# A fused layer of gated recurrence, attention and experts: most plain f32 products in four column tiles, a new order on every engine, sixteen places for probabilities

## The chip, the core and the metric

One core of a Trainium2 chip runs the whole program. Its engines, TensorE (PE, with weight loads PEld shown apart), VectorE (DVE), ScalarE (ACT), GpSimd (POOL) and SyncE (SP, which here only starts DMAs), each run their own list of instructions in order and meet through semaphores. The metric is the time of one execution in microseconds (us).

## The reference

32 sequences of 256 tokens with 128 features go through two residual blocks. In the first the kernel needs only the gate and the constant part, since the reference's scan starts from zero and multiplies the state by itself at each step, so it stays zero:

```python
x = x + _L0_attn_ref(_layernorm(x), ...)   # x_inner = x @ W_in + b_in; g = silu(x_inner @ W_g + b_g)
                                           # out = (y * g) @ W_out + b_out; _ln(x + out, norm_w, norm_b)
xn = layer_norm(x, g1, b1)                 # second block: attention, 16 heads of 8
q, k, v = xn @ Wq, xn @ Wk, xn @ Wv
attn = softmax(q k^T / sqrt(8)); o = attn @ v
x = x + o @ Wo
xf = layer_norm(x, g2, b2)                 # then 8 experts of 64 hidden, the best two of a token
topv, topi = top_k(xf @ Wg, 2); cw = one_hot(topi) * softmax(topv)
moe = sum_e cw_e * (relu(xf @ W1_e) @ W2_e)
return x + moe                             # inside a residual around the layer norm, all f32
```

## The kernel before

The tokens of one sequence make a batch, in two halves of 128 rows (`TT` = 2). Weights are folded once in the head of the program. A batch then passes through some forty steps, and every engine has a hand-written list of such steps in three parts: `head`, `slot` and `tail`. `slot(at)` runs 27 times, and `at(k)` is the batch k places after the slot's own, so that seven batches are in work at a time: batch +4 in its first layer norm and gate, +3 at queries and keys, +1 at the maxima, 0 at the exponentials, -1 at the attention's output, -2 and -3 at the experts. An engine's list is the order in which it works; nothing is scheduled at run time. A step waits with `wait_ge` on counters of other steps.

TensorE's steps, with the lines of the profile:

- `scores_to_reduce` (L1958) and `scores_to_weigh` (L1975): bf16 products of stacks of 62 or 64 rows, eight of each a batch (`PAIRS`). The first fills bank_m, from which VectorE takes maxima (`maxima`, L1375, 1.22 us), the second bank_s, from which ScalarE takes exponentials into `probs` (`exponential`, L925, 1.02 us). Both banks hold one step.
- `weigh` (L2014): probabilities times values, four a batch, f32, already in four tiles of 32 columns: each tile of the array holds its own weights and writes its own 32 partitions of the bank.
- f32 products with the whole array of 128 columns: `gate_inner` (L2072), `inner_out` (L2082), `queries_keys` (L2103), `value_rows` (L2117), `attended` (L2049), `gate_rows` (L2138), `expert_hidden` (L2153; its second half, j0 = 2, is already in tiles of 32), and `expert_out` (L2175).
- transposes by the identity: `turn_L`, `turn_third`, `turn_on`, `turn_fourth` (L2130), `turn_weighed` (L2030), and of 16 columns `turn_max` (L1996) and `turn_mix` (L2162).
- `keep_warm(n)`: n products of the identity into a spare part of bank_s, results unused, in head and tail.

The profile shows a full f32 product as two matmuls, here called passes; so a group of eight matmuls for `expert_out` is four products of 128 columns.

The stacks of queries and keys (`stack_high`, `stack_mid`, `stack_low`, L364) are 12 DMAs a batch, each started by SP; SP also moves the maxima (`shift`, L400), loads x (`next_x`), and takes the experts' mixing weights to DRAM and back, spread over the partitions (`mix_down`, `mix_up`). GpSimd then multiplies the hidden values by them (`mixed`, L749) for `expert_out`. `places` fills `v_one`, in which the values stand between zeros and ones, on GpSimd in the head.

## Time and profile before

| | us |
|---|---|
| median of 3 runs | 679.59 |
| lowest to highest | 678.74 to 680.94 |
| profiled execution | 678.66 |
| its span | 676.9 |
| TensorE busy | 654.1 |
| VectorE, ScalarE, GpSimd busy | 561.6, 555.5, 532.7 |

The profiled execution lies within the runs' spread; its span is 1.8 us shorter than its time. A matmul's start is recorded, while its end is modelled and overlaps the next one's start, so the distance from one group's start to the next group's start is what a group costs. Idle time on an engine that nobody waits for costs nothing. A row of a timeline joins neighbours of one kind: "x8" is eight matmuls.

### The profile page before, as it was taken

The numbers are of one execution on the slowest core, as the hardware profiler recorded it, in microseconds if no ns is written. First come the engines' busy times: TensorE is split into PE (matmuls) and PEld (weight loads), VectorE is DVE, ScalarE is ACT, GpSimd is POOL, SyncE is SP. The second block draws the span as 40 slices with busy tenths as digits, with TensorE's granted clock in tenths as the row PEclk, the third lists the DMA queues.
The fourth block names the chain that finished last, engine by engine and source line by source line (L and its number), as shares of the span: only waits on it lengthen the run. The fifth ranks groups of instructions, "written<-read, shape, count | busy, mean of one in ns | idle before, by whom it ended". The sixth has DMA issues, their size and how long they took to land.

```text
span 676.9 us, 21268 instructions
## 1 busy us (share of the span) xinstructions
PE 654.1 (97%) x6978; PEld 440.7 (65%) x6978; DVE 561.6 (83%) x1658; ACT 555.5 (82%) x1153; POOL 532.7 (79%) x882
## 2 busy tenths in 40 slices
PE   7899899999999999999999999999999999999887
PEld 7886465666666666666666666666666666555466
DVE  5538789989998889988999888998899989878642
ACT  1155899999999999999999999999999999877731
POOL 6798787888888888888888898888888889741323
PEclk9899999999999999999999999999999999999999
DMA  4022233232333433423233343343333343322122
GB/s 106 16 55 58 60 77 88 71 92 67 95 88 97 96 78 92 96 72 95 70 88 89 96 97 85 85 97 87 80 73 83 88 97 88 78 77 66 42 74 53
DMA packets 98350, 54.02 MB, mean 80 GB/s; under 512 B 13761, under 2 KB 98241, under 8 KB 98241
## 3 DMA queue, kind: packets, MB, share of 16 engines
q1 hardware_dynamic: 98240, 52.67, 31.8%
q8 instruction: 56, 0.92, 0.6%
q14 instruction: 54, 0.43, 0.2%
HBM read 22.49 MB, written 4.46 MB: 40 GB/s over the span
## 4 chain that ended last, share of the span: by engine, by line
PE 86%; DVE 4%; SPq 3%; issue 2%; POOL 2%; ACT 2%; DMA 2%; POOLq 0%; ACTq 0%; DVEq 0%
PE bank_o L2014 18%; PE bank_s L1975 10%; PE bank_m L1958 10%; PE bank_d L2175 9%; PE bank_d L2153 8%; PE bank_a L2082 4%; PE bank_a L2103 4%; PE bank_a L2072 4%; PE bank_c L2030 3%; PE bank_c L2049 3%; SPq L364 2%; PE bank_d L2138 2%; PE bank_c L2117 2%; PE bank_c L1996 2%; PE bank_s L1905 2%
## 5 line engine op out<-in xcount | busy, mean ns | idle before, releaser
L1375 DVE TENSOR_REDUCE neg_max<-bank_m 128x4 f32<-128x1024 f32 x256 | 311.8, 1218 | 45.9 <-PE bank_m L1958 37.9
L925 ACT ACTIVATE probs<-bank_s 128x1024 f32<-128x1024 f32 x256 | 262.0, 1023 | 21.7 <-PE bank_s L1975 20.6
L2014 PE MATMUL bank_o<-probs,v_one 128*32 128x256 f32 x2048 | 136.8, 385 | 0.0
L749 POOL TENSOR_TENSOR hidw<-hid,mix_wide 128x512 f32<-128x512 f32 x64 | 80.3, 1273 | 31.0 <-DMA mix_wide<-mix_dram 31.0
L1958 PE MATMUL bank_m<-k_stack,q_stack 62*128 62x256 bf16 x1024 | 99.4, 272 | 4.4 <-DVE neg_max L1375 3.6
L1975 PE MATMUL bank_s<-q_stack,k_stack 64*128 64x256 bf16 x1024 | 99.6, 272 | 2.9 <-ACT probs L925 2.7
L2014 PEld LDWEIGHTS bank_o<-probs,v_one 128*32 128x32 f32 x2048 | 53.5, 109 | 45.9 <-issue 19.7
L2175 PE MATMUL bank_d<-w,hidw 128*128 128x128 f32 x512 | 70.3, 281 | 2.1 <-POOL hidw L749 1.5
L2175 PEld LDWEIGHTS bank_d<-w,hidw 128*128 128x128 f32 x512 | 63.8, 191 | 10.5 <-issue 7.2
L2153 PE MATMUL bank_d<-n4T,w_1s 128*32 128x256 f32 (+1 forms) x640 | 66.9, 381 | 0.8 <-ACT hid L1067 0.7
L1958 PEld LDWEIGHTS bank_m<-k_stack,q_stack 62*128 62x128 bf16 x1024 | 38.4, 94 | 37.7 <-issue 12.4
L1975 PEld LDWEIGHTS bank_s<-q_stack,k_stack 64*128 64x128 bf16 x1024 | 37.0, 94 | 34.9 <-issue 21.4
L1067 ACT ACTIVATE hid<-bank_d,b 128x256 f32<-128x256 f32 x128 | 52.8, 465 | 4.4 <-PE bank_d L2153 4.4
L626 POOL TENSOR_SCALAR a<-r,mv,rstd 128x128 f32<-128x128 f32 x64 | 50.7, 796 | 3.4
L2153 PEld LDWEIGHTS bank_d<-n4T,w_1s 128*32 128x32 f32 (+1 forms) x640 | 37.9, 126 | 14.4 <-ACT hid L1067 1.3
L1905 PE MATMUL bank_s<-ident 128*128 128x128 f32 x322 | 44.4, 289 | 1.8 <-POOL iota_e L530 1.8
L719 POOL TENSOR_SCALAR ve<-mv 128x2 f32<-128x2 f32 x32 | 7.2, 226 | 48.5 <-DVE mv L1367 48.4
L699 POOL TENSOR_TENSOR parts<-rest,parts 128x512 bf16<-128x512 f32 x32 | 37.0, 1157 | 9.8 <-ACT parts L1050 9.8
L1905 PEld LDWEIGHTS bank_s<-ident 128*128 128x128 f32 x322 | 41.8, 204 | 3.6 <-POOL iota_e L530 1.8
L983 ACT ACTIVATE L<-xin,shift,rstd 128x128 f32<-128x128 f32 x64 | 27.8, 483 | 17.7 <-POOL shift L569 17.7
L690 POOL TENSOR_TENSOR rest<-qk,parts 128x512 f32<-128x512 f32 x32 | 37.1, 1161 | 2.5 <-ACT parts L1042 2.5
L1367 DVE BATCH_NORM_AGGREGATE mv<-stats 128x2 f32<-128x6 f32 x256 | 38.4, 171 | 0.2 <-issue 0.2
(130 smaller groups left out, 1355.9 us busy)
## 6 DMA issues: line engine op xcount, KB each, us to landing
mix_wide<-mix_dram SPq DMA_DIRECT2D x64, 256.0 KB, 4.0
q_stack<-parts SPq DMA_DIRECT2D x192, 64.0 KB, 2.3
k_stack<-parts SPq DMA_DIRECT2D x192, 64.0 KB, 2.1
xin<-in_L_attn_x_dram SPq DMA_DIRECT2D x32, 128.0 KB, 2.1
out_dram<-ob SPq DMA_DIRECT2D x32, 128.0 KB, 2.2
q_stack<-max_hi SPq DMA_DIRECT2D x64, 4.0 KB
q_stack<-max_lo SPq DMA_DIRECT2D x64, 4.0 KB
w<-in_L_ffn_W_dram SPq DMA_DIRECT2D x2, 256.0 KB, 3.2
```

Of the source, the lines that this page charges most:

```text
L626: eng.tensor_scalar(a[:, t, :], r[:, b.turnof(2), t, :], mv2[:, t, 0:1], rstd2[:, t:t + 1], ALU.subtract, ALU.mult).then_inc(a_ok.sem, 1)
L749: eng.tensor_tensor(hidw[:, :, ts], hid[:, b.turnof(2), :, ts], mix_wide[:, :, ts], ALU.mult)\
L925: eng.activation(probs[:, 2 * j % P_RING:2 * j % P_RING + 2, :, :].rearrange("p e t n -> p (e t n)"), bank_s[:, :], ACT.Exp).then_inc(p_ok ...
L1067: eng.activation(hid[:, b.turnof(2), j, :], bank_d[:, (j - j0) * N:(j - j0 + 1) * N], ACT.Relu, bias=b_1[:, j:j + 1]).then_inc(h_ok.sem, 1)
L1367: eng.bn_aggr(mv[:, t, :], st[:, t, :]).then_inc(ok.sem, 1)
L1375: eng.tensor_reduce(neg_max[:, b.turnof(2), j // 4, :, j % 4, :], bank_m[:, :].rearrange("p (g t n) -> p g t n", g=2, t=TT), AX_X, ALU.max ...
L1905: eng.matmul(bank_s[:, 512:512 + P], ident[:, :], ident[:, :], start=True, stop=True)
L1958: ins = eng.matmul(bank_m[:, (TT * g + t) * N:(TT * g + t + 1) * N], q_stack[k][rows, j, t * P:(t + 1) * P], k_stack[k][rows, j, :], start ...
L1975: ins = eng.matmul(bank_s[:, (TT * g + t) * N:(TT * g + t + 1) * N], k_stack[k][rows, PAIR_ORDER[j], t * P:(t + 1) * P], q_stack[k][rows, ...
L2014: ins = eng.matmul(bank_o[32 * j:32 * (j + 1), u * N:(u + 1) * N], v_one[:, k, t, PAIRS * rows + PAIR_ORDER[at], :], probs[:, (2 * at + ro ...
L2153: ins = eng.matmul(bank_d[c:c + wide, (j - j0) * N:(j - j0 + 1) * N], w_1s[:, j * P + c:j * P + c + wide], n4T[:, b.turnof(2), :], start=T ...
L2175: ins = eng.matmul(bank_d[:, t * D:(t + 1) * D], hidw[:, j, t * P:(t + 1) * P], w_2[:, j, :], start=(j == 0), stop=(j == HB - 1))
```

## The change

Four parts, all in one edit.

1. `attended`, `inner_out`, `queries_keys`, `value_rows` and `expert_out` are cut like this, from one product of 128 columns into four of 32, each writing its own 32 partitions. The sums are the same. `gate_inner`, `gate_rows`, the first half of `expert_hidden` and all transposes stay whole.

```diff
-                ins = eng.matmul(bank_d[:, t * D:(t + 1) * D], hidw[:, j, t * P:(t + 1) * P],
-                                 w_2[:, j, :], start=(j == 0), stop=(j == HB - 1))
+                for c in range(0, P, wide):
+                    ins = eng.matmul(bank_d[c:c + wide, t * D:(t + 1) * D], hidw[:, j, t * P + c:t * P + c + wide],
+                                     w_2[:, j, :], start=(j == 0), stop=(j == HB - 1))
```

2. Every list is written in another order. `turn_mix(b)` moves behind `expert_out(b - 1)` and waits for its result; `turn_fourth` no longer does:

```diff
@@ turn_fourth
-                if b.past(2):
-                    eng.wait_ge(ob_ok.sem, ob_ok.at(b.ago(2)))
-                elif b.past(1):
+                if b.past(1):
                     eng.wait_ge(mwT_ok.sem, mwT_ok.at(b.ago(1)))
@@ turn_mix
+                if b.past(1):
+                    eng.wait_ge(ob_ok.sem, ob_ok.at(b.ago(1)))
@@ expert_out
-                        eng.wait_ge(mwT_ok.sem, mwT_ok.at(b.ago(-1)))
+                        eng.wait_ge(h_ok.sem, h_ok.at(b.ago(-1)))
@@ VectorE, stats_first (and the same in stats_second, stats_third, stats_fourth)
+                if b.past(1):
+                    eng.wait_ge(mv1_ok.sem, mv1_ok.at(b.ago(1)))
```

3. `P_RING`, the places for weighed probabilities, is 16 in place of 8.

4. Head and tail: ScalarE starts the six key transfers of batch 0 (`keys_up`), `places` fills one batch's part of `v_one` at a time, other counts of `keep_warm`, and the last batch's mixing weights are spread by TensorE into bank_m and multiplied by VectorE, with no trip to DRAM:

```diff
-P_RING = 8
+TWO_QUEUES = 1
+P_RING = 16
@@ stack_up, on SP
-                        if pair[which] == part:
+                        if pair[which] == part and not (which and b.n < TWO_QUEUES):
@@ ScalarE
+            def keys_up(b, part):
+                ...
+                for t, pair in enumerate(TERMS):
+                    if pair[1] == part:
+                        eng.dma_start(k_stack[b.turnof(4)][t:P:LACE, :, :], parts[:, part, 1, :])\
+                           .then_inc(stacked[b.turnof(2)].sem, 16)
@@ GpSimd
+            def places(k):
+                eng.memset(v_one[:, k, :, :, :], 0.0).then_inc(s_zero, 1)
@@ VectorE
+            def mixed_here(b, t):
+                ...
+                eng.wait_ge(s_spread, t + 1)
+                ts = slice(t * P, (t + 1) * P)
+                eng.tensor_tensor(hidw[:, :, ts], hid[:, b.turnof(2), :, ts],
+                                  bank_m[:, t * 512:(t + 1) * 512].rearrange("p (j n) -> p j n", j=HB), ALU.mult)\
+                   .then_inc(hw_ok.sem, 1)
@@ TensorE
+            def spread(b, t):
+                ...
+                for j in range(HB):
+                    ins = eng.matmul(bank_m[:, t * 512 + j * P:t * 512 + (j + 1) * P], select[:, j, t, :], mix_wT[:, :],
+                                     start=True, stop=True)
+                ins.then_inc(s_spread, 1)
```

How the new order stands, at three places. On TensorE, in the second half of a slot (bank_o is weigh, w,hidw expert_out, nT queries_keys or value_rows), before:

```order
L2014 MATMUL bank_o<-probs,v_one 32x256 x8
L2162 MATMUL bank_d<-ident,mix_w 16x128
L2103 MATMUL bank_a<-nT,w_qkvs 128x256 x2
L2175 MATMUL bank_d<-w,hidw 128x128 x4
L1958 MATMUL bank_m<-k_stack,q_stack 128x256 x4
L1975 MATMUL bank_s<-q_stack,k_stack 128x256 x4
L2175 MATMUL bank_d<-w,hidw 128x128 x4
L2117 MATMUL bank_c<-w_qkvs,nT 128x128 x2
L1975 MATMUL bank_s<-q_stack,k_stack 128x256 x4
L1958 MATMUL bank_m<-k_stack,q_stack 128x256 x4
L2014 MATMUL bank_o<-probs,v_one 32x256 x8
```

and now:

```order
L2235 MATMUL bank_d<-w,hidw 32x128 x16
L2149 MATMUL bank_a<-nT,w_qkvs 32x256 x8
L2018 MATMUL bank_s<-q_stack,k_stack 128x256 x4
L2001 MATMUL bank_m<-k_stack,q_stack 128x256 x4
L2235 MATMUL bank_d<-w,hidw 32x128 x16
L2165 MATMUL bank_c<-w_qkvs,nT 32x128 x8
L2057 MATMUL bank_o<-probs,v_one 32x256 x8
L2018 MATMUL bank_s<-q_stack,k_stack 128x256 x4
L2001 MATMUL bank_m<-k_stack,q_stack 128x256 x4
L2209 MATMUL bank_d<-ident,mix_w 16x128
L2057 MATMUL bank_o<-probs,v_one 32x256 x8
```

expert_out now stands ahead of queries_keys, one weigh follows value_rows directly, and turn_mix has moved behind the next scores. On ScalarE, the stretch from LT_copy (L990 now, L992 before) to exponential 5, before:

```order
L992 ACTIVATE LT<-bank_a 128x256
L1050 ACTIVATE parts<-rest 128x512
L1067 ACTIVATE hid<-bank_d,b 128x256 x2
L1087 ACTIVATE x_kept<-x 128x256
L962 ACTIVATE onT<-bank_c 128x256
L1003 ACTIVATE th<-bank_a,b_z_half 128x256 x2
L925 ACTIVATE probs<-bank_s 128x1024
L1078 ACTIVATE L<-x,shift,rstd 128x128 x2
L925 ACTIVATE probs<-bank_s 128x1024
L1096 ACTIVATE e_gap<-gap 128x2
L971 ACTIVATE n<-x,shift,rstd 128x128 x2
L925 ACTIVATE probs<-bank_s 128x1024
```

and now:

```order
L1048 ACTIVATE parts<-rest 128x512
L923 ACTIVATE probs<-bank_s 128x1024
L1065 ACTIVATE hid<-bank_d,b 128x256 x2
L1001 ACTIVATE th<-bank_a,b_z_half 128x256 x2
L923 ACTIVATE probs<-bank_s 128x1024
L1107 ACTIVATE e_gap<-gap 128x2
L1085 ACTIVATE x_kept<-x 128x256
L960 ACTIVATE onT<-bank_c 128x256
L1076 ACTIVATE L<-x,shift,rstd 128x128 x2
L923 ACTIVATE probs<-bank_s 128x1024
L1065 ACTIVATE hid<-bank_d,b 128x256 x2
L969 ACTIVATE n<-x,shift,rstd 128x128 x2
```

Both halves of hidden (L1065) now come before centred_third (L969), and exponential 2 ahead of them. On SP in the head, the start of the stacks of batches 0 and 1, before:

```order
L364 DMA q_stack<-parts 16x8x256
L364 DMA k_stack<-parts 16x8x256
L364 DMA q_stack<-parts 16x8x256
L364 DMA k_stack<-parts 16x8x256
L364 DMA q_stack<-parts 16x8x256
L364 DMA k_stack<-parts 16x8x256 x2
```

and now:

```order
L368 DMA q_stack<-parts 16x8x256 x7
L368 DMA k_stack<-parts 16x8x256
L368 DMA q_stack<-parts 16x8x256
L368 DMA k_stack<-parts 16x8x256
L368 DMA q_stack<-parts 16x8x256
```

The keys of batch 0 have gone from SP's queue to ScalarE's, so that seven transfers of queries stand in a row.

## Rows read from the trace of the kernel before

**Rows 1.** The page, parts 1 and 4: busy time, and the chain by engine.

```profile
PE 654.1 (97%) x6978; PEld 440.7 (65%) x6978; DVE 561.6 (83%) x1658; ACT 555.5 (82%) x1153; POOL 532.7 (79%) x882
...
PE 86%; DVE 4%; SPq 3%; issue 2%; POOL 2%; ACT 2%; DMA 2%; POOLq 0%; ACTq 0%; DVEq 0%
```

**Rows 2.** Stretches: span, then busy us (instructions) by engine; PEclk, DMA share, GB/s.

```profile
302.65:321.42 18.77, 18.69 (x208) 12.41 (x208) 17.00 (x52) 17.21 (x37) 16.62 (x28) 1.00 0.43 108
```

**Rows 3.** Timeline of TensorE, one slot: start us, us, engine, line, op, names, shapes.

```profile
302.65 0.63 PE L2030 MATMUL bank_c<-ident,oT 128*128 128x128 f32 x4
...
307.09 1.07 PE L2014 MATMUL bank_o<-probs,v_one 128*32 128x256 f32 x16
307.98 1.05 PE L2153 MATMUL bank_d<-n4T,w_1s 128*32 128x256 f32 x16
308.96 0.39 PE L1958 MATMUL bank_m<-k_stack,q_stack 62*128 62x256 bf16 x4
...
309.50 0.71 PE L2049 MATMUL bank_c<-w_o,onT 128*128 128x128 f32 x4
310.05 1.06 PE L2082 MATMUL bank_a<-w_outs,gT 128*128 128x128 f32 x8
311.04 0.39 PE L1958 MATMUL bank_m<-k_stack,q_stack 62*128 62x256 bf16 x4
...
314.82 1.03 PE L2103 MATMUL bank_a<-nT,w_qkvs 128*128 128x256 f32 x4
315.68 1.05 PE L2175 MATMUL bank_d<-w,hidw 128*128 128x128 f32 x8
316.67 0.39 PE L1958 MATMUL bank_m<-k_stack,q_stack 62*128 62x256 bf16 x4
316.90 0.38 PE L1975 MATMUL bank_s<-q_stack,k_stack 64*128 64x256 bf16 x4
317.21 1.16 PE L2175 MATMUL bank_d<-w,hidw 128*128 128x128 f32 x8
318.21 0.61 PE L2117 MATMUL bank_c<-w_qkvs,nT 128*128 128x128 f32 x4
318.75 0.39 PE L1975 MATMUL bank_s<-q_stack,k_stack 64*128 64x256 bf16 x4
...
321.42 0.63 PE L2030 MATMUL bank_c<-ident,oT 128*128 128x128 f32 x4
```

**Rows 4.** Timeline of the weight loads under way at 311.82 to 311.83 us.

```profile
311.79 0.15 PEld L2014 LDWEIGHTS bank_o<-probs,v_one 128*32 128x32 f32 x7
```

**Rows 5.** By line, 76 to 78 us: TensorE's sequencer at waits of weigh, then scores_to_weigh.

```profile
L2009 PEldq EVENT_SEMAPHORE  x1: 51/51/51, 76.9 to 76.9; - x1
...
L1971 PEldq EVENT_SEMAPHORE  x1: 51/51/51, 77.3 to 77.3; - x1
```

**Rows 6.** Timeline of ScalarE, same slot; in brackets the idle time before.

```profile
317.32 1.02 ACT L925 ACTIVATE probs<-bank_s 128x1024 f32<-128x1024 f32 x1 [0.43 <-PE bank_s L1975]
```

**Rows 7.** Head: timeline of GpSimd, then the chain, then the timeline of TensorE.

```profile
12.00 3.51 POOL L535 MEMSET v_one<- 128x4096 f32 x1
...
45.04 2.06 DMA q_stack<-parts
...
76.92 0.39 PE L1958 MATMUL bank_m<-k_stack,q_stack 62*128 62x256 bf16 x4 [0.52 <-DMA q_stack<-parts]
...
94.50 0.40 PE L1975 MATMUL bank_s<-q_stack,k_stack 64*128 64x256 bf16 x4
```

**Rows 8.** The chain at the end of the tail: start us, us, what.

```profile
664.03 0.28 ACT mix_wT L1012
664.33 1.34 DMA mix_dram<-mix_wT
...
666.32 4.00 DMA mix_wide<-mix_dram
...
674.18 0.42 DVE ob L1609
```

More of the change, by code:

```diff
@@ L1155, in head @@
-                exponential(Batch(1), 0)
-                weighed_copy(Batch(0), 1)
-                exponential(Batch(1), 1)
-                max_high(Batch(1), 1)
-                part_high(Batch(3))
-                LT_copy(Batch(5))
-                exponential(Batch(1), 2)
-                keep(Batch(3))
-                part_mid(Batch(3))
-                onT_copy(Batch(0))
-                tangents(Batch(5))
-                exponential(Batch(1), 3)
-                scaled_third(Batch(3))
@@ new lines, in head @@
+                nT_copy(Batch(3))
+                exponential(Batch(0), 7)
+                biased_qk(Batch(3))
+                values(Batch(3))
+                part_high(Batch(3))
+                max_high(Batch(1), 1)
+                exponential(Batch(1), 0)
+                centred_first(Batch(5))
+                weighed_copy(Batch(0), 1)
+                keep(Batch(2))
+                exponential(Batch(1), 1)
+            def slot(at):
+                LT_copy(at(3))
+                part_mid(at(1))
+                exponential(at(-1), 2)
+                hidden(at(-3), 0)
+                tangents(at(3))
+                exponential(at(-1), 3)
+                gap_power(at(-3))
+                keep(at(1))
+                onT_copy(at(-2))
+                scaled_third(at(1))
+                exponential(at(-1), 4)
@@ L1190, in slot @@
-                LT_copy(at(4))
-                part_mid(at(2))
-                hidden(at(-2), 0)
-                keep(at(2))
-                onT_copy(at(-1))
-                tangents(at(4))
-                exponential(at(0), 3)
-                scaled_third(at(2))
-                exponential(at(0), 4)
-                gap_power(at(-2))
-                centred_third(at(3))
-                exponential(at(0), 5)
-                weighed_copy(at(0), 0)
-                max_high(at(1), 0)
-            def tail():
+            def tail():
+                keep(Batch(30))
+                exponential(Batch(28), 2)
+                hidden(Batch(26), 0)
+                exponential(Batch(28), 3)
+                onT_copy(Batch(27))
+                gap_power(Batch(26))
+                part_mid(Batch(30))
@@ L1488, in stats_fourth @@
                 eng.wait_ge(x2_ok.sem, x2_ok.at(b))
+                if b.past(1):
+                    eng.wait_ge(mv4_ok.sem, mv4_ok.at(b.ago(1)))
                 for t in range(TT):
@@ L2102, in queries_keys @@
                 for w in range(2):
-                    ins = eng.matmul(bank_a[:, w * N:(w + 1) * N], w_qkvs[:, w, :], nT[:, :], start=True, stop=True)
+                    for c in range(0, P, 32):
+                        ins = eng.matmul(bank_a[c:c + 32, w * N:(w + 1) * N], w_qkvs[:, w, c:c + 32], nT[:, :],
+                                         start=True, stop=True)
                 ins.then_inc(qk_up.sem, 1)
@@ L2395, in tail @@
+                scores_to_reduce(Batch(31), 7)
+                scores_to_weigh(Batch(30), 7)
                 turn_mix(Batch(28))
                 weigh(Batch(30), 2)
-                scores_to_reduce(Batch(31), 7)
-                scores_to_weigh(Batch(30), 7)
-                expert_out(Batch(27), 0)
-                expert_out(Batch(27), 1)
                 scores_to_weigh(Batch(31), 0)
+                turn_fourth(Batch(29))
+                weigh(Batch(30), 3)
+                gate_rows(Batch(29))
@@ L2412, in tail @@
-                weigh(Batch(31), 0)
+                expert_hidden(Batch(29), 2)
                 scores_to_weigh(Batch(31), 4)
+                weigh(Batch(31), 1)
                 attended(Batch(30))
-                expert_hidden(Batch(29), 2)
                 scores_to_weigh(Batch(31), 5)
-                weigh(Batch(31), 1)
+                expert_out(Batch(28), 0)
+                expert_out(Batch(28), 1)
+                scores_to_weigh(Batch(31), 6)
                 turn_mix(Batch(29))
-                scores_to_weigh(Batch(31), 6)
```

839 lines of the change are left out of this document (435 added, 404 removed).

## The prediction

> **What bounds the kernel now.** The page comes first: TensorE is busy for 97% of the span and carries 86% of the chain that ended last [rows 1]. The view by stretches shows why: in one turn of the loop, from 302.65 to 321.42 us, TensorE works 18.69 of 18.77 us at full granted clock, while VectorE works 17.00, ScalarE 17.21 and GpSimd 16.62 us [rows 2]. The transposes of turn_weighed stand at 302.65 and again at 321.42 [rows 3], so a slot is 18.77 us, and 27 slots make 507 of the 676.9 us. The rest is a head (the first slot begins with scores_to_weigh(2, 0), at 94.50 [rows 7]) and a tail of some 76 us. A busy TensorE is not a TensorE at its peak, so the slot has to be read from the starts of its blocks.
>
> **What a block costs.** Each f32 product runs as two passes. I read four numbers (us) from differences of starts [rows 3]. queries_keys, four passes of 256 columns, takes 0.86: 0.215 a pass. expert_out(…, 0), eight passes of 128 columns ending in scores, takes 0.99, and value_rows, four passes ending in scores, 0.54: a 128-column pass is 0.1125, an exit into scores 0.09. expert_out(…, 1) begins behind scores and goes on into value_rows, 1.00: entering whole-array f32 work costs 0.10, a weight load with nothing in front of it. In four tiles of 32 columns, weigh before expert_hidden(…, 2) takes 0.89 and expert_hidden(…, 2), left for scores, 0.98: with rounds of four tiles at the same 0.215, entry costs 0.03 and exit 0.12. So a round of four tiles takes as long as one whole pass, and what tiles save is the entry (32 columns to load in place of 128) and the small excess of a 128-column pass over half a 256-column one (0.1125 against 0.108).
>
> **Part 1, the products.** Tiled, a 128-column round should take 0.109. No row shows one, so this is the step with most risk. attended with inner_out was 0.55 + 0.99 = 1.54; it becomes 0.03 + 12 x 0.109 + 0.09 = 1.43. queries_keys and the first expert_out were 1.85 and stay 0.90 + 0.95 = 1.85, since the old pair entered f32 work free, from a transpose. The second expert_out was 1.00 and becomes 0.90; value_rows 0.54 becomes 0.44, with weigh behind it in the same mode (1.00 becomes 0.98). Sum: -0.33 a slot.
>
> **Part 2, the order.** expert_hidden(…, 0) now stands behind scores and pays an entry of 0.10 that gate_inner no longer pays; turn_L and turn_on now leave for scores, turn_third no longer enters from tiles. Repricing the untiled blocks from their starts gives +0.06. The sixteen blocks of scores take 4.55 us of the slot, with some waits in it; an unhindered pair takes 0.54 (308.96 to 309.50, 316.67 to 317.21 [rows 3]), eight pairs 4.34. If the new order waits nowhere, that is -0.21, and the slot becomes 18.77 - 0.33 + 0.06 - 0.21 = 18.29.
>
> It will wait somewhere: ScalarE has 17.21 us of work for 18.29. I walked its new slot with the durations in the trace (an exponential can start 0.42 us behind its scores, 316.90 to 317.32 [rows 3, 6], and takes 1.02). From LT_copy on ScalarE runs without a pause through three exponentials, both halves of hidden, tangents, keep, onT_copy, scaled_third and centred_third; exponential 5 ends about 13.4 us into the slot, and scores_to_weigh 6, which needs its bank, would be due at 13.26. gate_rows behind n4T_copy is as tight. I add 0.17: slot 18.45. VectorE, walked in the same way, keeps ahead of each reduction by 0.1 us or more; its new waits on mv of the batch before are met a slot earlier, at most 4 x 0.05 us (the duration of a semaphore instruction [rows 5]) inside 1.8 us of idle. GpSimd's second mixed now follows epsilon_second and ends 0.35 us before expert_out needs it. The turned mixing weights leave a slot later and have 9 of 12 us before mixed. On SP, stack_high now queues behind mix_up, but its stack is read over 10 us after it lands. Sixteen places for probabilities take no time themselves: no exponential of the old slot waited for weigh. Steady part: 27 x (18.77 - 18.45) = **-8.6**, between 0 and -13.
>
> **Part 3, the head.** GpSimd filled v_one for 3.51 us ahead of the first sigmoid [rows 7]; four smaller fills spread over the head free about 1.5 us. SP issued twelve stack transfers for batch 0 one after the other, the last at 45.04, landed 2.06 later [rows 7]; ScalarE now issues the six for keys (on an engine mostly idle then), and the last to land is set by part_low: about 43.8 in place of 47.1. Later the gain shrinks, since VectorE's reductions set the pace; scores of batch 2, which waited 0.5 us for their stack until 76.92 [rows 7], start near 74, and fewer blocks lie between them and the first slot. **-4.5**, between -1 and -8. The 35 fillers ahead of inner_out(0), 70 passes of 0.112, are 7.8 us and could themselves end late; they eat the early part of this gain.
>
> **Part 4, the tail.** The last batch's weights went to DRAM (1.34) and back (4.00), through GpSimd, before the last expert_out; VectorE's last sum came at 674.18 [rows 8]. Now TensorE spreads them: eight products, some 1.9 us, then VectorE multiplies and two expert_outs follow, about 5 us from the copy at 664.03 to the last sum in place of 10.2. Against that, turn_mix(31) must now wait for batch 30's result, which still goes by DRAM, some 2 us. Net -3.5, and -1 for the tiled products before: **-4.5**.
>
> **Sum.** 678.66 (the profiled execution, span 676.9) - 8.6 - 4.5 - 4.5 = 661.1; the median of the runs shown is 0.9 higher, so I say 661.5, own range 656 to 667.
>
> **Rivals.** (a) *ScalarE or VectorE holds the slot near 18.77*: 17.2 of 18.3 us leaves little room for a misplaced wait. Only head and tail gain: 670. (b) *No wait at all*: slot 18.29, -13, head -6, tail -6: 654. (c) *Slower: tiled 128-column rounds are bound by issue, not by columns.* A round then needs eight instructions in 0.109 us, where today's tiled rounds spread them over 0.215. Break-even: 27 x 32 rounds eat the 17.6 us when each takes 0.020 us more, 0.129, or 32 ns for a matmul with its load. The densest stretch, weigh and expert_hidden, runs 32 matmuls in 1.87 us [rows 3], 58 ns each; were that a limit, a round took 0.234, a slot 4.0 us more, the kernel about 770. Against it: seven loads for tiles have started within 0.04 us of the first [rows 4], and the sequencer, freed from a wait at 76.9, passed a whole weigh (16 matmuls with loads) and stood at the next wait at 77.3 [rows 5], some 25 ns for each. I take 0.08 for a limit beyond break-even, at 700 typically. (d) *Slower: a tile's load doesn't hide behind the other tiles' matmuls.* Each round then shows its 0.03 us, 32 x 0.025 = 0.8 a slot: 661.5 + 21.6 = 683. Today's rounds speak against it: with the same loss they would take 0.24, not 0.215. 0.04. (e) *Gains eaten up elsewhere*, within 0.3%: 679.
>
> The Trainium skill ("TensorE: Matmul & The Clock Gate", Part 3, The mechanism) says that LDWEIGHTS overlap in-flight MATMULs only when their row groups differ, and all four tiles here share their rows; by that rule (d) holds. The 0.89 us of weigh disagrees with it. The same page (Part 1) gives 62 ns for a MATMUL where the sequencer's microcode issues it, and about 25 ns as the floor otherwise: by the first, (c) comes near 780, by the second four tiles need 0.100 us and 661.5 stands. The sequencer's interval here bears out the second.
>
> **Chances.** Forecast 0.45, (a) 0.21, (b) 0.15, (c) 0.08, (d) 0.04, (e) 0.07. The range reaches from below (b) to past (a): 650 to 676. Faster by over 0.3% (about what a measurement can tell from no change) 0.81, within it 0.07, slower 0.12.
>
> **What would show it.** turn_weighed's starts 18.3 to 18.5 us apart; expert_out, now sixteen matmuls, 0.90 from start to start; the waits named by ScalarE in front of scores_to_weigh 6. First scores_to_weigh of the loop near 90; a last sum 5 us behind the last mix_wT. A round of 0.125 or more, or slots of 18.7 with idle TensorE, would make me wrong, and each says by which rival.

## The result

| | before | after |
|---|---|---|
| median of the runs, us | 680.27 (678.74 to 682.21) | 688.69 (687.28 to 689.05) |
| ratio, 95% interval | | 1.0125 (1.010 to 1.015) |
| span of the profiled execution | 676.9 | 685.5 |

The forecast was 661.5, in a range of 650 to 676. The changed kernel is 1.25% slower. Part 1 of its page, and the chain by engine:

```profile
PE 649.9 (95%) x10420; PEld 422.9 (62%) x10420; DVE 584.3 (85%) x1662; ACT 547.3 (80%) x1153; POOL 528.7 (77%) x883
...
PE 49%; DVE 19%; issue 15%; ACT 7%; POOL 4%; SPq 3%; DMA 3%; ACTq 0%; DVEq 0%; POOLq 0%
```

Against [rows 1], TensorE's work fell by 4 us. VectorE's grew by 23 us, though it had only four instructions more, and its share of the chain rose from 4% to 19%. Two turns of the loop, in the columns of [rows 2]:

```profile
284.64:303.84 19.20, 18.54 (x316) 11.95 (x316) 18.09 (x52) 16.89 (x37) 16.24 (x28) 1.00 0.33 87
323.03:341.48 18.45, 18.39 (x316) 11.92 (x316) 17.04 (x52) 16.82 (x37) 16.33 (x28) 1.00 0.36 90
```

The second took 18.45 us, the forecast's number. The first, and nearly all others, took 19.2: the same 52 instructions of VectorE were busy for 1.05 us more, and TensorE stood still for 0.66 us. The waits of TensorE from 115 to 580 us have one row in all:

```profile
engine line waited for: us in total, times, longest us
PE bank_m L2001 <- DVE neg_max L1389: 13.5, 22, 1.2
```

So scores_to_reduce waits for a reduction. In the long turn VectorE's timeline and GpSimd's show why (L1581 is gap, the difference of the two top scores of each row, 128x2):

```profile
287.71 0.23 DVE L1565 MAX8 top<-gate 128x8 f32<-128x8 f32 x2
287.85 0.47 DVE L1377 BATCH_NORM_STATS2 stats<-x 128x6 f32<-128x128 f32 x2
288.24 1.85 DVE L1581 TENSOR_TENSOR gap<-top 128x2 f32<-128x2 f32 x1
...
290.44 1.19 DVE L1389 TENSOR_REDUCE neg_max<-bank_m 128x4 f32<-128x1024 f32 x1
```

```profile
287.50 1.15 POOL L699 TENSOR_TENSOR parts<-rest,parts 128x512 bf16<-128x512 f32 x1
288.62 0.71 POOL L593 TENSOR_TENSOR Lb<-L,b_out_r 128x256 f32<-128x256 f32 x1
289.31 0.77 POOL L601 TENSOR_SCALAR sg<-th 128x256 f32<-128x256 f32 x2
290.60 0.23 POOL L658 TENSOR_SCALAR ve<-mv 128x2 f32<-128x2 f32 x1 [0.52 <-DVE mv L1381]
```

A subtraction of two numbers a partition took 1.85 us. It began inside GpSimd's part_low (L699) and ended at 290.09, with the last of GpSimd's unbroken row of four instructions (289.31 + 0.77 = 290.08; the last row stands for two). In the turn of 18.45 us gap began at 326.62, took 0.41 and ended at 327.03, when GpSimd passed from part_low (325.86 + 1.15) to the next instruction. Whether it slips in at such a border is what makes a turn 18.45 or 19.2. Of the 32 gaps 26 took more than 0.35 us, and each of these ended within 0.04 us of the end of a GpSimd instruction. Over all batches:

```profile
L1581 DVE TENSOR_TENSOR gap<-top 128x2 f32<-128x2 f32 x32 | 44.5, 1392 | 0.1
```

Before, gap stood between the two gated products, where GpSimd was at two instructions of 0.2 us, and took 0.15:

```profile
308.74 0.15 DVE L1542 TENSOR_TENSOR gap<-top 128x2 f32<-128x2 f32 x1
```

```profile
308.57 0.22 POOL L658 TENSOR_SCALAR ve<-mv 128x2 f32<-128x2 f32 x1
308.87 0.19 POOL L659 TENSOR_SCALAR ve<-mv 128x2 f32<-128x2 f32 x1
```

The new order moved it up behind the tops, into an unbroken row of long GpSimd instructions, and reduction 3 stands behind it.

For the whole kernel I cut the profiled execution at the starts of scores_to_weigh(2, 0) and (28, 0). The experiments' rows are explained below.

| us | to (2, 0) | 26 slots | from (28, 0) on | span |
|---|---|---|---|---|
| before | 94.50 | 487.03 | 95.34 | 676.9 |
| after | 92.74 | 494.63 | 98.11 | 685.5 |
| gap_form | 92.48 | 478.14 | 98.67 | 669.3 |
| gap_form_again | 92.88 | 478.26 | 95.48 | 666.6 |
| form_whole | 93.62 | 488.28 | 93.34 | 675.2 |
| before_tiled | 95.06 | 489.14 | 94.82 | 679.0 |
| form_onequeue | 96.03 | 478.14 | 94.01 | 668.2 |
| form_turn | 93.64 | 478.23 | 95.68 | 667.5 |
| form_spread | 93.64 | 478.23 | 94.24 | 666.1 |

After against before: -1.8, +7.6, +2.8. All three terms of the forecast (-4.5, -8.6, -4.5) missed, the middle one by most; only the head's lies in the range given for it (-1 to -8). The outer columns scatter from one execution to the next: profiles with the new order on every engine in the head have the loop's start at 92.5 to 93.9 (form_onequeue apart), those with the old order at 94.5 to 96.0.

### The profile page after: what moved, and what is told of

Its sections match the earlier page's. It is cut to its first block, busy times and chain, and to the rows that moved or that the text cites. A ratio compares the mean times of both kernels' runs of the same rounds, so it can differ in the third digit from the quotient of the medians.

```text
span 685.5 us, 28274 instructions
## 1 busy us (share of the span) xinstructions
PE 649.9 (95%) x10420; PEld 422.9 (62%) x10420; DVE 584.3 (85%) x1662; ACT 547.3 (80%) x1153; POOL 528.7 (77%) x883
## 4 chain that ended last, share of the span: by engine, by line
PE 49%; DVE 19%; issue 15%; ACT 7%; POOL 4%; SPq 3%; DMA 3%; ACTq 0%; DVEq 0%; POOLq 0%
PE bank_d L2235 9%; DVE neg_max L1389 9%; PE bank_o L2057 9%; PE bank_s L2018 6%; PE bank_m L2001 6%; PE bank_a L2149 3%; DVE gap L1581 3%; PE bank_a L2127 3%; PE bank_s L1950 3%; SPq L368 2%; PE bank_c L2093 2%; ACT L L981 2%; PE bank_c L2165 2%; PE bank_d L2198 2%; DVE on L1488 1%
## 5 line engine op out<-in xcount | busy, mean ns | idle before, releaser
L2001 PE MATMUL bank_m<-k_stack,q_stack 62*128 62x256 bf16 x1024 | 99.5, 272 | 19.0 <-DVE neg_max L1389 17.3
L749 POOL TENSOR_TENSOR hidw<-hid,mix_wide 128x512 f32<-128x512 f32 x62 | 79.2, 1281 | 35.5 <-ACT hid L1065 25.1
L2057 PEld LDWEIGHTS bank_o<-probs,v_one 128*32 128x32 f32 x2048 | 55.9, 109 | 40.1 <-issue 14.4
L2235 PE MATMUL bank_d<-w,hidw 128*32 128x128 f32 x2048 | 70.4, 280 | 2.4 <-POOL hidw L749 2.4
L2198 PE MATMUL bank_d<-n4T,w_1s 128*32 128x256 f32 (+1 forms) x640 | 69.7, 385 | 0.3 <-ACT hid L1065 0.3
L2018 PEld LDWEIGHTS bank_s<-q_stack,k_stack 64*128 64x128 bf16 x1024 | 39.0, 95 | 46.4 <-issue 29.9
L2235 PEld LDWEIGHTS bank_d<-w,hidw 128*32 128x32 f32 x2048 | 53.6, 111 | 15.5 <-issue 11.8
L1065 ACT ACTIVATE hid<-bank_d,b 128x256 f32<-128x256 f32 x128 | 53.6, 475 | 3.1 <-PE bank_d L2198 3.1
L1031 ACT ACTIVATE qk<-bank_a,b_qk 128x256 f32<-128x256 f32 x64 | 26.8, 470 | 23.5 <-PE bank_a L2149 23.5
L1581 DVE TENSOR_TENSOR gap<-top 128x2 f32<-128x2 f32 x32 | 44.5, 1392 | 0.1
L1950 PE MATMUL bank_s<-ident 128*128 128x128 f32 x292 | 42.3, 292 | 1.8 <-POOL iota_e L533 1.8
L1950 PEld LDWEIGHTS bank_s<-ident 128*128 128x128 f32 x292 | 37.9, 202 | 6.0 <-issue 3.9
L699 POOL TENSOR_TENSOR parts<-rest,parts 128x512 bf16<-128x512 f32 x32 | 37.1, 1159 | 3.0 <-ACT parts L1048 3.0
```

The costliest lines, as they stand in the source:

```text
L749: eng.tensor_tensor(hidw[:, :, ts], hid[:, b.turnof(2), :, ts], mix_wide[:, :, ts], ALU.mult)\
L1065: eng.activation(hid[:, b.turnof(2), j, :], bank_d[:, (j - j0) * N:(j - j0 + 1) * N], ACT.Relu, bias=b_1[:, j:j + 1]).then_inc(h_ok.sem, 1)
L1581: eng.tensor_tensor(gap[:, :], top[:, :, 1], top[:, :, 0], ALU.subtract).then_inc(gap_ok.sem, 1)
L1950: eng.matmul(bank_s[:, 512:512 + P], ident[:, :], ident[:, :], start=True, stop=True)
L2001: ins = eng.matmul(bank_m[:, (TT * g + t) * N:(TT * g + t + 1) * N], q_stack[k][rows, j, t * P:(t + 1) * P], k_stack[k][rows, j, :], start ...
L2018: ins = eng.matmul(bank_s[:, (TT * g + t) * N:(TT * g + t + 1) * N], k_stack[k][rows, PAIR_ORDER[j], t * P:(t + 1) * P], q_stack[k][rows, ...
```

## Experiments

Theory G: gap is held by GpSimd, and that costs the steady part some 16 us. Theory V: VectorE is simply full in this order. The tail and the head are tried apart.

**gap_late** moves gap on VectorE from behind stats_third to behind reduction 3, and its users with it.

```diff
@@ VectorE, slot
                 stats_third(at(3))
-                gaps(at(-2))
...
                 maxima(at(1), 3)
+                gaps(at(-2))
                 tops_float(at(-2))
-                denominator(at(-2))
                 gated(at(4), 0)
                 gated(at(4), 1)
                 maxima(at(1), 4)
+                denominator(at(-2))
@@ ScalarE, slot
-                gap_power(at(-3))
                 keep(at(1))
                 onT_copy(at(-2))
                 scaled_third(at(1))
+                gap_power(at(-3))
```

> The changed kernel, with one VectorE instruction of the slot moved: the difference of the two top scores (gap, 128x2) goes from behind stats_third to behind reduction 3, the denominator behind reduction 4, and ScalarE's power of the gap behind scaled_third. Theory G (gap is held until GpSimd's running instructions end, 1.85 us in place of 0.15, and reduction 3 and with it the scores behind it come 0.6 us late): gap takes 0.2 us or less in every slot, each slot is 18.45 us as in the three slots of the changed kernel in which gap was short, 24 slots take 443 in place of 458 us, and the kernel about 674. Rival V (VectorE is simply full in this order, and whatever stands ahead of reduction 3 makes it late): the slot stays at 19.0 to 19.2, the kernel at 687 or more. Rival S (ScalarE, given the wait, holds the slot instead): 18.7 to 18.9, 679 to 682.

Measured: 688.21, ratio to before 1.013 (1.0113 to 1.0146); turns of 19.15. G's forecast of 18.45 and 674 missed, and by the time alone V had won. The rows of the two small instructions say otherwise (us of one in ns, min/median/max):

```profile
L1581 DVE TENSOR_TENSOR gap<-top x32: 140/152/332, 102.3 to 669.8; 128x2 f32<-128x2 f32 x32
```

```profile
L1595 DVE TENSOR_SCALAR denom<-e_gap x32: 152/1184/1235, 104.5 to 670.3; 128x2 f32<-128x2 f32 x32
```

and in one turn:

```profile
293.06 1.19 DVE L1595 TENSOR_SCALAR denom<-e_gap 128x2 f32<-128x2 f32 x1
```

```profile
292.94 1.27 POOL L749 TENSOR_TENSOR hidw<-hid,mix_wide 128x512 f32<-128x512 f32 x1
```

Gap is short again, as G said, and the denominator, which I had moved one reduction later, now fell into GpSimd's mixed (L749) and was held until that ended. The undoing carried the fault to the next instruction. TensorE still waited for reductions, 14.4 us in 23 waits between 115 and 580 us. That the denominator is what made them late is read from these rows; this run alone doesn't rule V out. So the place has to be checked for every small instruction that moves.

**gap_form** leaves every instruction in the place of the changed kernel and writes gap as two subtractions of a column.

```diff
-                eng.tensor_tensor(gap[:, :], top[:, :, 1], top[:, :, 0], ALU.subtract).then_inc(gap_ok.sem, 1)
+                for t in range(TT):
+                    ins = eng.tensor_scalar(gap[:, t:t + 1], top[:, t, 1:2], top[:, t, 0:1], None, ALU.subtract)
+                ins.then_inc(gap_ok.sem, 1)
```

> The changed kernel, with the order left as it is and gap written otherwise: two subtractions of a column (the second score's column, less the first as a scalar for each partition) in place of one instruction with two tensors. If the hold comes with two tensor operands in SBUF: two instructions of some 0.15 us each, slots of 18.45, kernel about 674. If every f32 instruction of VectorE from SBUF to SBUF is held (in the head a 128x2 of this kind took 3.35 us while GpSimd filled v_one): one of the two takes about 1.8 us, slots of 19.2, kernel about 689.

Measured: 670.03, ratio 0.988 (0.983 to 0.993). One line of arithmetic takes 17 to 19 us from the changed kernel: 18.7 between the medians, 17.3 when each is taken against the runs of before beside it (8.4 slower, 8.8 faster), 16.5 in the steady part of the profiles.

```profile
L1582 DVE TENSOR_SCALAR gap<-top x64: 192/202/215, 98.8 to 649.8; 128x1 f32<-128x1 f32 x64
```

```profile
259.79:278.24 18.45, 18.40 (x315) 11.91 (x315) 16.91 (x53) 16.81 (x37) 16.31 (x28) 1.00 0.37 89
```

Every turn of the loop now takes 18.45, with one more VectorE instruction in it. Theory V is out.

**gap_columns** keeps two tensors, with one column each.

```diff
-                eng.tensor_tensor(gap[:, :], top[:, :, 1], top[:, :, 0], ALU.subtract).then_inc(gap_ok.sem, 1)
+                for t in range(TT):
+                    ins = eng.tensor_tensor(gap[:, t:t + 1], top[:, t, 1:2], top[:, t, 0:1], ALU.subtract)
+                ins.then_inc(gap_ok.sem, 1)
```

> The changed kernel, gap as two instructions of one column (128x1) with two tensors each, in the same place. gap_form held the number of columns and the number of tensors down at once; gap_late showed a 128x2 with one tensor and a constant (denominator) held for 1.2 us under GpSimd's mixed. If two tensors in SBUF are enough for the hold: one of the two is held as before (about 1.8 us), slots of 19.2, kernel 689. If the hold takes more than one element a partition: two instructions of 0.15 to 0.2, slots of 18.45, kernel 670.

Measured: 691.83, ratio 1.0176 (1.0158 to 1.0194); turns of 19.28.

```profile
L1582 DVE TENSOR_TENSOR gap<-top x64: 138/160/2524, 99.6 to 670.4; 128x1 f32<-128x1 f32 x64
```

Two tensors in SBUF are enough, at one element a partition: the first of the two instructions is held, the second runs free. The denominator (one tensor and a constant, 128x2) was held too, a 128x1 with one tensor was not. What tells those two apart, the second column or the constant, wasn't tried.

**before_gap_early** puts the old kernel's gap where GpSimd's part_low has just begun.

```diff
                 tops(at(-2))
+                gaps(at(-2))
                 tops_at(at(-2), 0)
...
                 gated(at(4), 0)
-                gaps(at(-2))
                 gated(at(4), 1)
```

> The kernel before, with gap moved on VectorE from between the two gated products to right behind the tops, where GpSimd's part_low (1.16 us) has just begun. Theory G: gap takes 0.8 to 1.0 us in every slot in place of 0.15 and ends with GpSimd's instruction; reduction 3 sat idle for 0.50 us there, so the cover is short by 0.3 us and the kernel is 0 to 8 us slower. If gap's length in the changed kernel had another cause (its queue, a semaphore), it stays at 0.15 here and the kernel at 680.

Measured: 679.55, ratio 1.0015 (1.0003 to 1.0027); turns of 18.77.

```profile
L1542 DVE TENSOR_TENSOR gap<-top x32: 142/882/1129, 102.0 to 662.1; 128x2 f32<-128x2 f32 x32
```

The hold appears in the old kernel as forecast, and costs no more than 2 us in all: reduction 3 had been idle for 0.50 us there. A hold has a price only where the reduction behind it has no slack.

**before_tiled** cuts the five products into tiles and keeps the old order (the first hunk of the change, in all five).

> The kernel before with its whole order, and only the five products cut into four tiles of 32 columns. By the prices of the prediction's first part: about 0.33 us less work for TensorE in a slot, slots of 18.45 to 18.5 where nothing else waits, kernel about 8 us faster, 672. If in the old order VectorE's or ScalarE's work sets the pace once TensorE is faster, the slot stays above 18.65 and the gain is under 4 us. If tiles cost more than the rows say, slots above 18.77.

Measured: 681.98, ratio 1.0043 (1.0028 to 1.0058). The expected 18.45 to 18.5 and 672 missed. Undisturbed turns take 18.71: the tiles alone are worth 0.06. The starts of the blocks say where the rest stayed: attended with inner_out is 0.09 shorter and the second expert_out 0.10, but turn_mix ahead of queries_keys is some 0.09 longer (0.20 for 0.12, a change from a whole-array turn to tiles), queries_keys itself 0.03, and value_rows, left for scores as before, is no shorter (0.55 for 0.54). The disturbed turns, of 18.8 to 19.8 us, cost some 3.7 us in all, more than the tiles bring. In some of them scores wait for the transfer of the shift rows, which accounts for 2.6:

```profile
PE bank_s L1975 <- DMA q_stack<-max_lo: 2.6, 5, 0.9
```

**form_whole** is the counterpart: gap_form with the five products whole again, the new order alone.

> The kernel of gap_form with attended, inner_out, queries_keys, value_rows and expert_out as one product of 128 columns again: the new order alone. In the old order the tiles alone brought 0.06 us a slot (18.77 to 18.71), since each change between whole-array products and tiles costs 0.09 to 0.12. If tiles and order only pay together, a slot here is about 18.8 (0.11 more for attended and inner_out, 0.07 for queries_keys and the first expert_out, 0.10 for the second, 0.10 for value_rows, 0.02 for weigh behind it: 18.85) and the kernel 679 to 680. If the order is what brings the gain, slots stay at 18.45 to 18.55 and the kernel at 671 to 673.

Measured: 677.49, ratio 0.9968 (0.9953 to 0.9983); all turns 18.85, as worked out. Order alone costs the steady part 1.3 us, tiles alone 2.1, both together gain 8.9. They pay only together. In a turn the tiles are worth 0.40 in the new order (18.85 to 18.45) and 0.06 in the old; the new order puts tiled products next to each other, and so saves changes between tiles and whole-array work. The expectation priced these changes block by block and got the 18.85; no run tried them one by one.

**form_onequeue** sets `TWO_QUEUES = 0` in gap_form and drops ScalarE's three calls of keys_up.

> The kernel of gap_form with the six key transfers of batch 0 back on SP's queue. By the prediction's third part the stack of batch 0 is then complete 3 us later (first scores near 46.7 in place of 43.5), and less is lost by the start of the loop. If VectorE and SP's queue set the head behind that point, scores_to_weigh(2, 0) starts within 1 us of gap_form's 92.48; if the early stack is what carries the head's gain, at 94.5 or later.

Measured, in a single run of 670.06: the first scores at 46.98 (gap_form 43.47), scores_to_weigh(2, 0) at 96.03 (92.48). The second outcome holds. Six profiles with the same head as gap_form have 43.5 to 44.7 and 92.5 to 93.6, so the early stack is worth 2.3 to 3.5 us, and all of it arrives at the loop. Whether the rest of the new head won or lost anything can't be told: 96.03 stands beside 94.5 to 96.0 in three profiles with the old head.

**form_turn** is gap_form with the last turn of mixing weights taken ahead of expert_out(30).

```diff
@@ turn_mix
-                if b.past(1):
+                if b.past(1) and b.n + 1 < B:
                     eng.wait_ge(ob_ok.sem, ob_ok.at(b.ago(1)))
@@ expert_out
                         eng.wait_ge(h_ok.sem, h_ok.at(b.ago(-1)))
+                        if b.n + 2 == B:
+                            eng.wait_ge(mwT_ok.sem, mwT_ok.at(b.ago(-1)))
@@ TensorE, tail
+                turn_mix(Batch(31))
+                keep_warm(1)
+                spread(Batch(31), 0)
+                spread(Batch(31), 1)
                 expert_out(Batch(30), 0)
                 keep_warm(1)
                 expert_out(Batch(30), 1)
-                keep_warm(2)
-                turn_mix(Batch(31))
-                keep_warm(1)
-                spread(Batch(31), 0)
-                spread(Batch(31), 1)
+                keep_warm(3)
```

> The kernel of gap_form (the gap as two columns), and in the tail the turn of the last batch's mixing weights, and their spread by TensorE, moved ahead of expert_out(30); turn_mix(31) then no longer waits for result(30), and expert_out(30) waits for the copy of the turned weights in its place. In gap_form mix_w(31) was ready at 651.7 us and was turned at 660.6, behind result(30) at 660.0. Theory T (in the tail each turn of weights stands behind the result of the batch before, a chain of turn, DRAM and back, products, result of 12 to 14 us a batch): the last sum comes 3 us behind result(30) in place of 6.6, the kernel about 3.7 us faster than gap_form, 666.3. Rival: the spread now delays expert_out(30) by its 2 us and the gain is under 1.7 us.

The end of VectorE's timeline in the changed kernel (mix_w ready, results 30 and 31), then in form_turn:

```profile
669.40 0.18 DVE L1638 TENSOR_TENSOR mix_w<-pick 128x16 f32<-128x16 f32 x1
675.89 0.42 DVE L1648 TENSOR_TENSOR ob<-bank_d,x 128x256 f32<-128x256 f32 x1 [6.31 <-PE bank_d L2235]
678.38 1.48 DVE L1545 TENSOR_TENSOR hidw<-hid,bank_m 128x512 f32<-128x512 f32 x2 [2.06 <-PE bank_m L2219]
682.81 0.42 DVE L1648 TENSOR_TENSOR ob<-bank_d,x 128x256 f32<-128x256 f32 x1 [2.94 <-PE bank_d L2235]
```

```profile
652.94 0.18 DVE L1640 TENSOR_TENSOR mix_w<-pick 128x16 f32<-128x16 f32 x1
661.48 0.42 DVE L1650 TENSOR_TENSOR ob<-bank_d,x 128x256 f32<-128x256 f32 x1 [8.36 <-PE bank_d L2239]
661.82 1.28 DVE L1545 TENSOR_TENSOR hidw<-hid,bank_m 128x512 f32<-128x512 f32 x2
664.87 0.42 DVE L1650 TENSOR_TENSOR ob<-bank_d,x 128x256 f32<-128x256 f32 x1 [1.77 <-PE bank_d L2239]
```

Measured: 668.06, ratio 0.983 (0.9809 to 0.9852), clear of the same program as gap_form run again below (0.9862 to 0.9895). The last sum comes 3.4 us behind result 30 in place of 6.9 (6.6 in gap_form). But in both of these the last products ran partly at the lower granted clock; where gap_form's program kept 1.00 to its end (gap_form_again, form_ring8, form_onequeue) it took 5.25. So the wait is worth 1.9 us at full clock, not the 3.7 expected, and the medians give 2.0 (3 when each is taken against its own runs of before). The tail of this profile as a whole, 95.7, is no shorter than the 94.0 to 98.7 of gap_form's program.

**form_spread** goes on from form_turn: batch 30's weights are spread by TensorE too, without DRAM and without GpSimd.

```diff
@@ TensorE, tail (and spread(30, 1) behind expert_hidden(31, 0))
                 turn_fourth(Batch(31))
-                keep_warm(2)
+                spread(Batch(30), 0)
@@ VectorE, tail
                 mix_sum(Batch(31))
+                mixed_here(Batch(30), 0)
+                mixed_here(Batch(30), 1)
                 result(Batch(30))
@@ SP and GpSimd, tail
-                mix_down(Batch(30))
-                mix_up(Batch(30))
-                mixed(Batch(30), 0)
-                mixed(Batch(30), 1)
```

> The kernel of form_turn, with batch 30's mixing weights too spread by TensorE into bank_m and multiplied by VectorE, in place of the trip to DRAM and GpSimd's mixed: in form_turn the copy of its turned weights came at 647.9 us and the first hidw at 656.7, TensorE then stood idle and part of the last 7 us ran at half the granted clock. Theory T (turn, DRAM, back is the chain of the tail): expert_out(30) starts behind the last expert_hidden, some 3 us earlier, the clock stays at 1.00 to the end, and the last sum comes 10.5 to 12 us behind the last expert_hidden(31, 0), where form_turn took 14.1: 663 to 665. Rival (the last batch's own chain, gates to mixing weights, ends last whatever is done with batch 30): less than 1 us gained, 667 to 668.

Measured: 667.90, ratio 0.9821 (0.9795 to 0.9846), no different from form_turn. From expert_hidden(31, 0) to the last sum it took 10.9 us (652.51 to 663.43) where form_turn took 14.1 (650.75 to 664.87), as expected. But expert_hidden(31, 0) came 1.8 us later counted from scores_to_weigh(28, 0), and the tail as a whole is 1.4 shorter. Theory T has the size of the piece right; over half of it was lost ahead of it, and the runs' scatter hides the rest. The expected 663 to 665 missed.

**form_ring8** sets `P_RING = 8` in gap_form.

> The kernel of gap_form with 8 places for weighed probabilities in place of 16. If no exponential waits for a place, slots of 18.45 and 670, as gap_form. If the new order, in which weigh(…, 2) stands late, needs more than 8 places, exponentials wait for weigh and the slot is longer.

Measured: 670.85, ratio 0.9877 (0.9858 to 0.9897), turns of 18.45: sixteen places bring nothing here.

**gap_form_again** and **form_warm** (gap_form with `keep_warm(13)` in place of `keep_warm(5)` ahead of expert_out(30)) ask why equal tails differ in length.

> The kernel of gap_form once more, unchanged, beside form_warm on the same chip: slots of 18.45, 670. Its tail from scores_to_weigh(28, 0) to the end took 98.7 us in the profile of gap_form, 96.1 and 94.0 in those of form_ring8 and form_onequeue, whose tails are the same program. If the difference is how long the last batch's weights take to DRAM and back, and the clock that falls in a wait for them, the tail's length here goes with the time from mix_wT's copy to hidw of batch 30 (8.4 us at 98.7) and with the granted clock of the last 10 us.

> The kernel of gap_form with 8 more filler turns (16 matmuls, 1.8 us) ahead of expert_out(30, 0), where TensorE sat idle for 2.42 us and then ran at the lower granted clock (0.55 and 0.50 in two of the stretches of the last 12.5 us; expert_out(31) took 3.20 us there and 1.9 at full clock). If the idle time brings the clock down: 1.00 to the end, expert_out(31) 1.9 us, 1 to 3 us faster than gap_form where its clock falls. If not, the clock falls here too and nothing is gained.

Stretches of gap_form near its end, then its expert_out(30) and that of gap_form_again:

```profile
656.80:659.30 2.50, 2.50 (x46) 1.90 (x38) 0.00 (x0) 0.00 (x0) 0.58 (x1) 0.55 0.00 0
659.30:661.80 2.50, 2.37 (x27) 1.77 (x16) 0.42 (x1) 0.27 (x1) 0.00 (x0) 0.77 0.15 44
661.80:664.30 2.50, 2.50 (x43) 2.32 (x45) 1.38 (x2) 0.00 (x0) 0.00 (x0) 0.92 0.06 15
664.30:666.80 2.50, 2.27 (x44) 1.81 (x36) 0.18 (x1) 0.00 (x0) 0.00 (x0) 0.50 0.00 0
```

```profile
656.20 1.17 PE L2237 MATMUL bank_d<-w,hidw 128*32 128x128 f32 x32 [2.42 <-POOL hidw L749]
658.03 1.94 PE L2237 MATMUL bank_d<-w,hidw 128*32 128x128 f32 x32
```

```profile
656.11 1.08 PE L2237 MATMUL bank_d<-w,hidw 128*32 128x128 f32 x32 [1.83 <-POOL hidw L749]
657.54 1.08 PE L2237 MATMUL bank_d<-w,hidw 128*32 128x128 f32 x32
```

And a stretch near the end of form_turn:

```profile
660.00:662.50 2.50, 2.50 (x33) 2.03 (x26) 1.02 (x3) 0.00 (x0) 0.00 (x0) 0.50 0.02 7
```

Measured: gap_form_again 670.30, ratio 0.9879 (0.9862 to 0.9895), span 666.6, clock 1.00 to its end; form_warm 669.71, ratio 0.9868 (0.9853 to 0.9883). In gap_form TensorE stood idle for 2.42 us, and a microsecond into the next products the granted clock fell from 2.4 to 1.2 GHz (0.55, 0.50): the same 32 matmuls took 1.94 us in place of 1.08. In gap_form_again it had been idle for 1.83 us, in form_warm for 0.41, and the clock stayed at 1.00. That looks like a rule of idle time, but two other profiles speak against it. In the changed kernel the longest idle time near the end was 1.31 us, at 672, and the clock fell at 679 (0.74 and 0.58 in 678 to 683 us; its last 64 matmuls took 3.62 us where gap_form_again and form_warm took 1.95). In form_turn none was over 0.4 us between 641 and 659, and the clock fell at 659 all the same. So what brings it down stays open. Form_warm doesn't settle it either, since gap_form_again kept its clock without the added fillers.

The low clock is no rarity of one profile. Mean clock and time of the nine executions of gap_form's program go together: 668.4 us twice at 1.000, 669.0 to 670.3 at 0.996 to 0.997, 670.7 to 672.4 at 0.994 to 0.995, 675.1 at 0.992. So part of gap_form's tail of 98.7 us is the low clock, and four of the nine executions have a mean clock as low as its profile's; its span stands 2.7 us above that of the same program run again. The time from the copy of batch 30's weights to hidw, which the expectation named beside the clock, was 8.4 us in gap_form, and 6.7 to 7.8 in the three other profiles of this program with their tails of 94.0 to 96.1. The fillers gave a narrower spread (668.7 to 670.8, against 668.4 to 672.4) but no lower median that the intervals could tell.

## Why the prediction was wrong

**Part 1, the products: right.** In gap_form, start to start: attended and inner_out 1.45 (266.70 to 268.15; I said 1.43), the first expert_out 0.89 and queries_keys 0.98 (0.90 and 0.95), the second expert_out 0.89 (0.90), value_rows 0.44 and weigh behind it 0.98 (as said). The rows of one turn:

```profile
270.67 1.08 PE L2237 MATMUL bank_d<-w,hidw 128*32 128x128 f32 x32
271.56 1.05 PE L2151 MATMUL bank_a<-nT,w_qkvs 128*32 128x256 f32 x16
272.54 0.39 PE L2020 MATMUL bank_s<-q_stack,k_stack 64*128 64x256 bf16 x4
...
273.98 0.62 PE L2167 MATMUL bank_c<-w_qkvs,nT 128*32 128x128 f32 x16
274.42 1.05 PE L2059 MATMUL bank_o<-probs,v_one 128*32 128x256 f32 x16
275.40 0.39 PE L2020 MATMUL bank_s<-q_stack,k_stack 64*128 64x256 bf16 x4
```

A tiled 128-column round takes 0.11, so rivals (c), issue, and (d), loads in sight, are out. The -0.33 holds only where the tiled products stand together, as the sum had them: in the new order the tiles are worth 0.40 a turn, in the old one 0.06. The Trainium skill's rule that LDWEIGHTS overlap MATMULs in flight only when their row groups differ ("TensorE: Matmul & The Clock Gate", Part 3, The mechanism) doesn't hold in these rows, as it didn't for weigh.

**Part 2, the order: the step that failed.** "VectorE, walked in the same way, keeps ahead of each reduction by 0.1 us or more." I walked it with gap at its 0.15 us of before, though its place had changed. At the new place it takes 1.85, and the 0.1 us of slack turns into a wait of 0.61. The slot's sum held: with that one instruction in another form it is 18.45, the steady part -8.9 against -8.6. Its terms are less exact than their sum, since order without tiles (form_whole) is +0.08 a turn, where +0.06 - 0.21 + 0.17 = +0.02 was said, and the tiles -0.40 where -0.33 was said; that these cancel is luck. The hold is worth 494.63 - 478.14 = 16.5 us. Rival (a) named VectorE as holder of the slot near 18.77, for want of room, not for a hold, and ended at 670; no rival had a slot above the old one for such a cause. The trace of before had the hint. GpSimd's fill of v_one ran from 12.00 for 3.51 us [rows 7], and VectorE's line-by-line view gave a mean of 3347 ns for a 128x2 there; in the tail gap once took 1.26 us (from 636.67), beside two runs of mixed that took 2.51 (from 636.64). I used neither.

The Trainium skill ("SBUF — State Buffer", Who interferes with whom) has the rule: a VectorE instruction with two SBUF inputs contends with a GpSimd instruction that reads SBUF, one in a two-port mode contends with GpSimd too, and the one that issues first keeps the shared pair for its whole instruction while the other is blocked. The runs agree that two SBUF inputs are enough (gap 1.85 us, in gap_columns up to 2.52); which mode the denominator ran in no row shows. They differ in length: gap waited through three further GpSimd instructions that followed without a pause.

**Part 3, the head: mechanism right, later half missed.** First scores at 43.7 (stack at 43.8 said), scores of batch 2 at 74.1 (74 said), the loop's first scores_to_weigh at 92.74 (near 90 said). The key transfers bring 2.3 to 3.5 us, to the end of the head. "Fewer blocks lie between them and the first slot" is the part that failed: it needed 16 us from the scores of batch 2 on, it took 18.6, and before took 17.6 (76.92 to 94.50). The block counts barely differ: eight scores_to_reduce for nine before, and the same eight scores_to_weigh and five weighs; TensorE was busy for 16.2 us of the 18.6. The loop's first scores_to_weigh waited for its shift rows, max_lo of which VectorE had ready at 88.24. SP issued them only behind twelve stack transfers of batch 3, begun at 80.98:

```profile
85.23 1.84 SPq L368 DMA_DIRECT2D q_stack<-parts  x1
87.12 1.32 SPq L368 DMA_DIRECT2D k_stack<-parts  x2
88.48 1.24 SPq L368 DMA_DIRECT2D q_stack<-parts  x2
89.77 0.60 SPq L368 DMA_DIRECT2D k_stack<-parts  x1
90.48 0.55 SPq L404 DMA_DIRECT2D q_stack<-max_hi  x1
91.07 0.52 SPq L404 DMA_DIRECT2D q_stack<-max_lo  x1
```

```profile
92.74 0.39 PE L2018 MATMUL bank_s<-q_stack,k_stack 64*128 64x256 bf16 x4 [0.84 <-DMA q_stack<-max_lo]
```

I had the transfers of batch 0 in the sum and not those of batch 3. That SP's row is the cause of this wait was read, not tried, and the wait is the smaller part: in four profiles with the new order (form_turn, gap_late, form_whole, form_onequeue) the same scores_to_weigh didn't wait for it, and the stretch still took 17.7 to 18.1 us. What else holds it above 16 stays open.

**Part 4, the tail: a wait counted once that comes with every batch.** I gave turn_mix(31) 2 us for result(30). In the rows above mix_w(31) was ready at 669.58 and turned behind result(30) at 676.46, 6.9 us later; what that wait costs is another thing, and form_turn, which takes it out, gives 1.9 us between result 30 and the last sum at full clock and 2.0 in the medians, near my 2. What I left out is that every turn of the tail now stands behind a result: the results of batches 28 to 30 follow each other 13.0 and 12.0 us apart where before had 11.0 and 9.4. That this comes from the turns is read, not tried; form_turn took out the last alone. Copy to last sum took 6.0 us (5 said), 1.7 of it the low clock. The tails of gap_form's program, 94.0 to 98.7 us by profile, lie around before's 95.3. That leaves the tail's gain at nothing, where I had 4.5.

**The sum.** Without the hold the change gives 670, 1.2% faster than before and inside the range; 8.5 us above my forecast, from head and tail. With the hold it is 688.7. Two slips in my sums are small beside that: 661.1 + 0.9 is 662.0, not 661.5, and the tail's 10.2 - 5 - 2 is 3.2, not 3.5. Rival (b), a slot of 18.29, is out too: the slot of 18.45 is the sum I had, though the 0.17 in it for ScalarE was not measured by itself. The best version, form_turn (668.06) or form_spread (667.90), is 1.7 to 1.8% faster than before.

## What to carry to other kernels

When a small VectorE instruction moves, lay it beside GpSimd's timeline at the new place: with two tensors from SBUF it may last as long as GpSimd stays busy, whatever its size, and a profile in which it is short says nothing of another place. A mean that jumps tenfold for one line (0.15 to 1.39 us) between two kernels is the first thing to look for; the cure can be another form of the same arithmetic and not another order. Form_turn still has such a hold in its tail, where prob (128x2, two tensors from SBUF) took 1.23 us from 644.37, beside a mixed that ended at 645.59. And where a step is moved behind "the result of the batch before", follow it round through all batches of the tail, since it may stand behind a result in each of them. Compare tails only at the same granted clock: of the 3.2 us that form_turn seemed to gain on gap_form's profile 1.3 was the clock.

## What the runs showed that I had not expected

- The length of the hold: 1.85 us over the rest of part_low and three further GpSimd instructions that came without a pause, 0.41 where gap slipped in at the first border, up to 2.52 in gap_columns.
- TensorE's granted clock fell to 1.2 GHz after 2.42 us of idle time near the end of gap_form and stayed at 2.4 GHz after 1.83 us in the same program, but in form_turn it fell with no idle time over 0.4 us in the 18 us before.
- Tiles and order interact through single changes between whole-array work and tiles: a turn of 16 columns ahead of a tiled product takes 0.20 us from start to start (before_tiled), 0.12 ahead of a whole one (before).
- The kernels with 10,400 TensorE instructions show 83 packets of instructions in the queue part of the page, those with 7,000 show 56. In the former 31 to 45 of SP's issues took over 1 us (25 in before and form_whole, 16 in before_gap_early), and the time from the copy of batch 30's weights to hidw was 6.7 to 8.9 us (6.5 in before, form_whole and before_gap_early). That the fetching of instructions delays the transfers is a guess; no run tried it.
